# Edge layers of a graph network: weighed rows laid out with the body's slots innermost, and empty second halves of bodies not gathered

**Trace summary.** How to read it: one execution, slowest core, us unless ns; L and a number is a source line. 1 busy time by engine, 2 the same in 40 slices (tenths; PEclk the granted TensorE clock), 3 DMA queues, 4 the chain that set the end, 5 groups by cost and what they waited for, 6 DMA issues and landing times. The chain is left out here.

```text
span 10209.5 us, 223970 instructions
## 1 busy us (share of the span) xinstructions
PE 6767.8 (66%) x64938; PEld 5493.8 (54%) x64939; DVE 7705.1 (75%) x22255; ACT 5835.6 (57%) x12496; POOL 6571.3 (64%) x5757
## 2 busy tenths in 40 slices
PE   3893986366665666656666478778878877466665
PEld 2882985255554555545555355555555533466664
DVE  9779776477776777767777699989989931577776
ACT  4224226366664666646666389979979920355543
POOL 0777750277776777767777568768858811666665
PEclk8555556578887787877888799999999988677777
DMA  0110115432322323223232312112212264222222
GB/s 23 54 45 15 59 41 197 146 51 53 52 53 45 51 53 52 53 44 51 53 52 52 49 47 59 52 47 59 52 46 59 55 208 165 47 46 46 46 46 44
DMA packets 422026, 630.49 MB, mean 62 GB/s; under 512 B 275527, under 2 KB 332321, under 8 KB 398217
## 3 DMA queue, kind: packets, MB, share of 16 engines
q0 software_dynamic: 192432, 385.10, 18.9%
q1 hardware_dynamic: 162096, 158.87, 5.0%
q10 hardware_dynamic: 67401, 85.32, 2.4%
HBM read 527.43 MB, written 103.02 MB: 62 GB/s over the span
## 5 line engine op out<-in xcount | busy, mean ns | idle before, releaser
L895 POOL DMA_INDIRECT l_land<-table,l_words x3744 | 3604.5, 963 | 1343.1 <-issue 1173.3
L1700 POOL DMA_INDIRECT ell<-gat_stage_pay,gat_stage_at x816 | 1695.6, 2078 | 248.7 <-issue 248.7
L1379 PE MATMUL left_product_ps<-k_w,messageT 128*128 128x128 f32 x5616 | 1053.3, 345 | 531.4 <-ACT messageT L1414 531.4
L1379 PEld LDWEIGHTS left_product_ps<-k_w,messageT 128*128 128x128 f32 x5616 | 888.4, 241 | 737.4 <-ACT messageT L1414 737.4
L2250 PE MATMUL rel_ps<-relation_parts,hot 128*128 128x128 bf16 x11328 | 833.1, 248 | 424.6 <-DVE hot L2349 424.6
L1797 ACT COPY gat_probT<-gat_ps 128x512 f32<-128x512 f32 (+1 forms) x2100 | 1016.8, 551 | 80.7 <-PE gat_ps L1740 63.4
L2250 PEld LDWEIGHTS rel_ps<-relation_parts,hot 128*128 128x128 bf16 x11328 | 812.7, 114 | 445.7 <-DVE hot L2349 445.7
L1373 PE MATMUL left_turned_ps<-ident,message 128*128 128x128 f32 x2808 | 560.0, 334 | 723.3 <-DVE message L1505 723.2
L244 POOL DMA_INDIRECT ell<-pay,position x816 | 842.0, 1032 | 291.4 <-issue 282.2
L1430 ACT ACTIVATE weighed<-kept,l_prob 128x128 f32 x2784 | 889.2, 391 | 59.1 <-ACT l_prob L961 59.1
L1373 PEld LDWEIGHTS left_turned_ps<-ident,message 128*128 128x128 f32 x2808 | 388.9, 174 | 822.4 <-DVE message L1505 818.9
(11 more groups left out here) (332 smaller groups left out, 15759.2 us busy)
## 6 DMA issues: line engine op xcount, KB each, us to landing
gcn_edges<-counts SPq DMA_DIRECT2D x50, 1600.0 KB, 8.4
l_land<-table,l_words POOLq DMA_INDIRECT x3744
rows<-low_dram SPq DMA_DIRECT2D x34, 1536.0 KB
counts<-pair_turned_sb ACTq DMA_DIRECT2D x12, 3200.0 KB, 9.4
logs<-pair_logs ACTq DMA_DIRECT2D x12, 3200.0 KB, 18.2
ell<-pay,position POOLq DMA_INDIRECT x816
ell<-gat_stage_pay,gat_stage_at POOLq DMA_INDIRECT x816
l_words<-ell SPq DMA_DIRECT2D x476, 8.0 KB
```

The lines of the kernel that those rows point to most:

```text
L895: pool.indirect_dma_start(self.land[:, p, s, :], None, table[:, :], bass.IndirectOffsetOnAxis(ap=self.words[:, p, s, 0:1], axis=0)).then_i ...
L1379: mm = pe.matmul(right_ps[:, k * H + j, :], messageT[:, k, j, :], k_w[:, :], start=True, stop=True)
L1700: pool.indirect_dma_start(c.ells[1][:, :], bass.IndirectOffsetOnAxis(ap=stage_at[n % 2][:, t:t + 1], axis=0), stage_pay[n % 2][:, t, :], N ...
```

**Timings so far.**

| | before |
|---|---|
| median of 3 runs | 10227.45 us (10224.87 to 10234.99) |
| the profiled execution, its time | 10211.38 us |
| its span in the trace | 10209.5 us |
| mean granted TensorE clock, share of full | 0.789 |
| VectorE busy | 7705.1 us (75%) |
| TensorE busy | 6767.8 us (66%) |
| GpSimd busy | 6571.3 us (64%) |
| ScalarE busy | 5835.6 us (57%) |

**Reference program.**

```python
# first edge layer, N_HOPS = 3
for _ in range(N_HOPS):
    h = agg[head]; t = agg[tail]                     # t: one gathered row per edge
    right = jnp.tanh(rel * t @ k_w)
    att = jnp.sum((h @ q_w) * right, axis=1)
    e = jnp.exp(att - seg_max[head])
    w = e / seg_sum[head]
    summed = jax.ops.segment_sum(w[:, None] * rel * t, head, num_segments=n)
    ...
# last edge layer, one pass
comp = ent_emb[src] + rel_emb[rel_id]                # one gathered row per edge
score = jnp.sum(comp * ent_emb[dst], axis=-1)
...
neigh = jax.ops.segment_sum(comp * norm[:, None], dst, num_segments=n_nodes)
return jnp.tanh(neigh @ neigh_w)
```

**Patch.** The tile `weighed` turns from [P, S, D] to [P, D, S] in both edge layers: ScalarE writes each slot's row with a step of 8 elements, and VectorE's sum over the 8 slots reads neighbours. The loops of SyncE and GpSimd over bodies go by blocks now, and the second half of a body is gathered only where the plan has one; which semaphore the second half counts on goes by the parity of second halves. The last, unscored body is no longer gathered; SyncE passes it on with nothing landed. In the first layer GpSimd reads the plan into registers once and its 25 block loops are unrolled. VectorE clears the second halves of the landing buffers once per layer. The diff, cut:

```diff
     def open(self, v):
+        self.nc.vector.memset(self.land[:, :, H:S, :], 0.0)
+        v.drain()
         for h in range(HALVES):
             v.sem_inc(self.rows_used[h], 2)
-    def in_pairs(self, eng, bodies, visit):
-        with eng.Fori(0, self.of_parity(bodies, 0)) as j:
-            visit(j * 2, j, 0)
-            with eng.If(j * 2 + 1 < bodies):
-                visit(j * 2 + 1, j, 1)
+    def each_body(self, eng, visit):
+        with eng.Fori(0, self.z.blocks) as b:
+            many, whole, first = self.block(eng, b)
+            seconds = self.second(eng, b)
+            with eng.Fori(0, many) as i:
+                visit(eng.snap((first + i)...), i < whole, seconds + i)
+    def by_parity(self, eng, n, visit):
+        with eng.If((n & 1) < 1):
+            visit(0)
+        with eng.If((n & 1) > 0):
+            visit(1)
     def feed(self, sp, hop, bodies, kinds_done=None):
...
-        def step(n, j, p):
-            for h in range(HALVES):
-                stand(sp, self.sp_turns, self.rows_in[p][h],
-                      (hop * self.of_parity(bodies, p) + j) * (16 * H) + 16 * H)
-                sp.sem_inc(self.rows_ready[h], 1)
-                if not h:
-                    self.pass_words(sp, base + n + 1)
...
+        def step(n, has_second, seconds):
+            def first_half(p):
+                stand(sp, self.sp_turns, self.rows_in[p][0],
+                      (hop * self.of_parity(bodies + (-1), p) + (n >> 1)) * (16 * H) + 16 * H)
+                sp.sem_inc(self.rows_ready[0], 1)
+            self.by_parity(sp, n, first_half)
+            self.pass_words(sp, base + n + 1)
+            s = hop * all_seconds + seconds
+            with sp.If(has_second):
+                self.by_parity(sp, sp.snap(s), lambda q: stand(sp, self.sp_turns, self.rows_in[q][1],
+                                                               (s >> 1) * (16 * H) + 16 * H))
+            sp.sem_inc(self.rows_ready[1], 1)
+            self.by_parity(sp, n, lambda p: go_on(n, p))
+        self.each_body(sp, step)
+        for h in range(HALVES):
+            sp.sem_inc(self.rows_ready[h], 1)
+        self.pass_words(sp, base + bodies)
...
+    def gather_by_plan(self, pool, hop, bodies, table, words):
...
+        for b, word in enumerate(words):
...
+            with pool.Fori(0, many) as i:
+                n = pool.snap(first + i)
+                def both(p):
+                    stand(pool, self.turns, self.words_ready, hop * (bodies + 2) + n + 1)
+                    stand(pool, self.turns, self.rows_used[0], hop * bodies + n + 1)
+                    half(p, 0, self.rows_in[p][0])
+                    with pool.If(i < whole):
+                        stand(pool, self.turns, self.rows_used[1], hop * bodies + n + 1)
+                        self.by_parity(pool, pool.snap(s0 + i), lambda q: half(p, 1, self.rows_in[q][1]))
+                self.by_parity(pool, n, both)
+            seconds = s0 + whole
...
-        V.tensor_reduce(part[:, :], weighed[:, :, :].rearrange("p s f -> p f s"), AX.X, ALU.add)
+        V.tensor_reduce(part[:, :], weighed[:, :, :], AX.X, ALU.add)
...
-        weighed = sb("weighed", [P, S, D])
+        weighed = sb("weighed", [P, D, S])
...
                         last = nc.scalar.activation(
-                            weighed[:, s, :], kept[:, bass.ds(n % 2, 1), s, :].rearrange("p a d -> p (a d)"),
+                            weighed[:, :, s], kept[:, bass.ds(n % 2, 1), s, :].rearrange("p a d -> p (a d)"),
                             ACT.Copy, scale=soft.prob[:, s, :])
```

More of the change, by code:

```diff
@@ L849, in of_parity @@
         return (bodies + (1 - p)) >> 1
-    def in_pairs(self, eng, bodies, visit):
-        with eng.Fori(0, self.of_parity(bodies, 0)) as j:
-            visit(j * 2, j, 0)
-            with eng.If(j * 2 + 1 < bodies):
-                visit(j * 2 + 1, j, 1)
+    def each_body(self, eng, visit):
[3 more added lines that the diff above has]
+            with eng.Fori(0, many) as i:
+                visit(eng.snap((first + i).with_bounds(min_val=0, max_val=self.z.bodies - 1)), i < whole, seconds + i)
+    def by_parity(self, eng, n, visit):
[3 more added lines that the diff above has]
+            visit(1)
     def load_words(self, sp, body, p):
@@ L868, in feed @@
         base = hop * (bodies + 2)
+        all_seconds = self.all_second(sp)
         self.load_words(sp, 0, 0)
@@ L871, in feed, with go_on @@
         self.load_words(sp, 1, 1)
-        def step(n, j, p):
-            for h in range(HALVES):
-                stand(sp, self.sp_turns, self.rows_in[p][h],
-                      (hop * self.of_parity(bodies, p) + j) * (16 * H) + 16 * H)
-                sp.sem_inc(self.rows_ready[h], 1)
-                if not h:
-                    self.pass_words(sp, base + n + 1)
+        def go_on(n, p):
             if kinds_done:
@@ L882, in step @@
             self.load_words(sp, n + 2, p)
-        self.in_pairs(sp, bodies, step)
+        def step(n, has_second, seconds):
[11 more added lines that the diff above has]
+            self.by_parity(sp, n, lambda p: go_on(n, p))
@@ L885, in feed @@
+        self.each_body(sp, step)
+        for h in range(HALVES):
+            sp.sem_inc(self.rows_ready[h], 1)
+        self.pass_words(sp, base + bodies)
+        last = sp.snap(bodies + (-1))
+        self.by_parity(sp, last, lambda p: go_on(last, p))
         self.pass_words(sp, base + bodies + 1)
     def gather_all(self, pool, hop, bodies, table):
[L889 to L897, removed]
@@ L899, in gather_all, with half, step @@
-        self.in_pairs(pool, bodies, step)
+        all_seconds = self.all_second(pool)
+        def half(p, h, landed):
+            for s in range(h * H, (h + 1) * H):
+                pool.indirect_dma_start(
+                    self.land[:, p, s, :], None, table[:, :],
+                    bass.IndirectOffsetOnAxis(ap=self.words[:, p, s, 0:1], axis=0)).then_inc(landed, 16)
+        def step(n, has_second, seconds):
+            s = hop * all_seconds + seconds
+            def both(p):
+                stand(pool, self.turns, self.words_ready, hop * (bodies + 2) + n + 1)
+                stand(pool, self.turns, self.rows_used[0], hop * bodies + n + 1)
+                half(p, 0, self.rows_in[p][0])
+                with pool.If(has_second):
+                    stand(pool, self.turns, self.rows_used[1], hop * bodies + n + 1)
+                    self.by_parity(pool, pool.snap(s), lambda q: half(p, 1, self.rows_in[q][1]))
+            self.by_parity(pool, n, both)
@@ new lines, in gather_all, with read_plan, half, both @@
+        self.each_body(pool, step)
+    def read_plan(self, pool):
+        return [pool.value_load(self.plan[0:1, b:b + 1], min_val=1, max_val=(1 << 31) - 1)
+                for b in range(self.z.blocks)]
+    def gather_by_plan(self, pool, hop, bodies, table, words):
+        most = self.z.bodies
+        def half(p, h, landed):
+            for s in range(h * H, (h + 1) * H):
+                pool.indirect_dma_start(
+                    self.land[:, p, s, :], None, table[:, :],
+                    bass.IndirectOffsetOnAxis(ap=self.words[:, p, s, 0:1], axis=0)).then_inc(landed, 16)
+        seconds = hop * self.all_second(pool)
+        for b, word in enumerate(words):
+            halves = word & ((1 << HALF_BITS) - 1)
+            many = pool.snap(((halves + 1) >> 1).with_bounds(min_val=1, max_val=most))
+            whole = pool.snap((halves >> 1).with_bounds(min_val=0, max_val=most))
+            first = pool.snap((word >> HALF_BITS).with_bounds(min_val=0, max_val=most))
+            s0 = pool.snap(seconds)
+            with pool.Fori(0, many) as i:
+                n = pool.snap(first + i)
+                def both(p):
+                    stand(pool, self.turns, self.words_ready, hop * (bodies + 2) + n + 1)
+                    stand(pool, self.turns, self.rows_used[0], hop * bodies + n + 1)
+                    half(p, 0, self.rows_in[p][0])
+                    with pool.If(i < whole):
+                        stand(pool, self.turns, self.rows_used[1], hop * bodies + n + 1)
+                        self.by_parity(pool, pool.snap(s0 + i), lambda q: half(p, 1, self.rows_in[q][1]))
+                self.by_parity(pool, n, both)
+            seconds = s0 + whole
@@ L1337, in _ @@
                 all_bodies = stream.total(pool)
+                words = stream.read_plan(pool)
                 with pool.Fori(0, HOPS) as hop:
@@ L1343, in _ @@
                     stand(pool, stream.turns, stream.table_in, hop * z.stored + z.stored)
-                    stream.gather_all(pool, hop, pool.snap(all_bodies + 1), c.table)
+                    stream.gather_by_plan(pool, hop, pool.snap(all_bodies + 1), c.table, words)
             @block.tensor
@@ L2197, in composed_attention @@
         product = sb("l3_product", [P, S, D])
-        weighed = sb("weighed3", [P, S, D])
+        weighed = sb("weighed3", [P, D, S])
         h_now = sb("h_now", [P, D])
```

**Estimate beforehand.** GpSimd's gather queue was taken to bound the first edge layer, VectorE the last. Savings of 114 us in three hops and 60 us in the last layer made 174 us, 10,053 us; predicted 10,055 us, between 9,950 and 10,190 us.

**Effect.** The edit saved 0.55% of the run time.

The changed kernel takes 10,165.97 us (median of 8 runs, 10,160.2 to 10,181.19), the kernel before beside it 10,224.28 us (8 runs): a ratio of 0.9945, 95% interval 0.9934 to 0.9955. It is faster by 58 us, about a third of the 172 us that were forecast.

What follows compares the result with a forecast made beforehand.

Steps and rivals of the forecast that it cites:

- the mechanism that the forecast named: First edge layer: GpSimd's gather queue bounds it; each halved body spares four gathers, 5.0 us, partly lost waiting for indices.
- one term of the sum: Three hops: skipped halves, less GpSimd's standing, and the dropped unscored body were to save 114 us.
- The step that failed: Hops, after each halved body: GpSimd waits about 2.2 us for indices, leaving 2.8 of 5.0 us; 34 us a hop.
- The number of odd blocks: Blocks with an odd number of halves, each giving one halved body a hop: estimated at about 12 of 25.
- The body that was gathered at the end of each hop and never scored: End of each hop: dropping its 10 us of gathers saves only about 4, as the last scored body's chain is exposed.
- The faster sum hidden behind the gathers: First edge layer: VectorE's quicker sum over slots stays hidden behind GpSimd's gathers there; no saving was counted.
- The last layer, 60 us forecast: Last layer, paced by VectorE: faster sum saves 0.77 us for each of 116 bodies, 89 us; 60 us stay after ScalarE.
- The deduction of a third for ScalarE: Last layer: a third taken off the 89 us in case ScalarE's 388 ns activations grow with the stepped write.
- New conditionals on GpSimd, the way to slower: Hops: conditionals and waits no longer hidden under gathers; two 0.85 us pauses a body give about 10,640 us; slower 0.10.

**Why the forecast was too high by 114 us.**

The forecast was 172 us faster; 58 us were measured. The direction was right, and so was the mechanism that the forecast named; one term of the sum was far too large, and two smaller losses in the hops were not in it.

**The main cause: a halved body saves GpSimd 5.0 us of gathers and costs it 4.2 us of standing.** A halved body is the last body of a block with an odd number of halves, of which only four gathers are issued now. In both kernels SyncE passes on the indices of the next body only when the rows of the current body's first half have landed. With eight gathers a body, 5 us of gathers of the second half were still to be issued when the fourth had ended, and hid the chain: in the first hop of the kernel before, the indices were passed on a median of 3.4 us before the next body's first gather started. With four, GpSimd has nothing to do. Behind the 13 halved bodies of the first hop it stands 58.8 us, 54.9 us more than the usual 0.30 us each; 52 gathers spared are 65 us. Moving the passing of indices ahead of the wait for the rows, and nothing else, made the changed kernel 111 us faster and cut these stops to 17.7 us a hop.

**The step that failed** was "GpSimd stands about 2.2 us behind every halved body, and 2.8 us are left". This wait for landed rows and passed indices was seen, but its length was read from the first body of a hop, from the end of the fourth gather to VectorE's start (2.10 us by the rows; the forecast took 2.2). It has three parts, and two were wrong. The rows took 3.12 us to land, not the 1.6 us of that first body: about half of the slots that a halved body gathers are empty (248 of 512 on average), and all their indices point at one row. With the empty slots spread over 128 rows the landing took 1.53 us and the kernel was 78 us faster. And from the passing of the indices to GpSimd's next gather 1.03 us go by, which a release of VectorE doesn't show. 0.37 us are SyncE's own. The sum is 4.52 us, or 4.2 us more than the usual 0.30, against the 2.2 us read. So each hop should have gained 13 times 0.8, about 10 us, where the forecast had 34 us for 12 bodies: 24 us a hop, 72 of the 114 us. The number of odd blocks, 12 estimated, was 13: no matter.

**What else a hop lost.** The body that was gathered at the end of each hop and never scored is gone; that was forecast at 4 us of its 10. In the first hop the 60 gathers fewer made 75 us, the stops behind halved bodies took 54.9, other stops 6.7 more than before (16.3 against 9.6 us), and the gathers' own time grew by 6 ns each, 5 us. That leaves 8 us, and 8.8 us were measured from the first to the last gather of the hop. From the last gather to the next hop's first it then took 76.7 us instead of 71.5, which fits what the unscored body had hidden: by that it was worth 4.8 us, about as forecast. So the first hop is 3.6 us shorter, where 38 us were forecast; the three together are 13 us shorter (3,693.2 for 3,706.6 us), not 114. The other stops and the longer gathers, some 12 us in the first hop, had no term in the forecast, and what causes them was not traced further. The first hop also starts 8 us later, at 2,037.6 us instead of 2,029.5. With the skipped halves alone it was 2,038.4 us and with the layout alone 2,030.4, so it goes with the skipped halves. In the trace of the changed kernel GpSimd reads the 25 words of the plan from 1,987.8 to 2,001.5 us, and its next transfers start at 2,002.7 us instead of 1,995.4: 7.3 of the 8 us.

**The faster sum hidden behind the gathers, worth nothing in the hops.** Nearly right: with the layout alone the three hops were 14.8 us shorter, 0.04 us a body of the 0.70 us that the sum lost, 11 us of it in gathers that took 4 ns less each.

**The last layer, 60 us forecast.** The layout alone shortened it by 36 us, the whole change by 41. A reduction along the line was put at 1.15 us for 1,024 elements, from one of 3,200 elements that takes 3.49 us; it takes 1.22 us, so 0.70 us a body and not 0.77 were saved. The deduction of a third for ScalarE was too small: its activations grew from 388 to 500 ns, and the wait for them from 0.52 to 0.79 us a body. 0.70 less 0.27 is 0.43 us a body, 50 us; the other 9 to 14 us were not traced further. The skipped halves gave nothing here (the last layer was 1 us longer with them alone), because GpSimd has slack in it.

**New conditionals on GpSimd, the way to slower.** They cost nothing that shows: between gathers of one body, and at most body boundaries, the idle time is 0.30 us as before. Nor is the 1.03 us from passed indices to the next gather theirs: at the one long stop in a hop of the kernel before, 6.35 us, it was 1.02 us.

**The parts by themselves.** The layout alone gives 59 us, the skipped halves alone 22, both together 58. The two intervals and the change of chip between the comparisons allow for an error of some 20 us, so whether the parts hinder each other is left open. What is settled is that the skipped halves give little as long as GpSimd stands behind them, and that with the two repairs (indices passed on before the rows are waited for, empty slots spread over 128 rows) the change comes to 0.9813 of the time of before (0.9797 to 0.9830), while the same two repairs on the kernel before give 1.0002.

**What to carry to other kernels.**

When work is taken out of a queue that never stands, look for what was released while that work ran: every signal that came "early enough" behind it now has its full chain in the open, and each link of the chain (landing, the passing engine, the start of the waiting engine) has to be sized at the place where the work goes, not at the first one in the trace. A signal that doesn't need the event it stands behind should be ahead of it; here that was one line moved, and it was worth more than the change. And the items that a change treats specially are special in other ways too: the halved bodies are ends of blocks, and that is where two thirds of the empty slots lie.

**What the runs showed of the hardware.**

- A gather of 128 rows of 512 B at the end of a halved body lands 1.5 us after its instruction's end when the empty slots' rows differ. Where the empty slots all ask for the same row of HBM, it was a mean of 3.12 and up to 7.3 us (510 of 512 slots empty), and spreading the same reads over 128 rows brought it back to 1.53 us. The instruction itself takes 0.95 us in either case, so its duration gives no hint of this. Before the change there were late rows too (7.9 us at the first half of the first block's last body), and nothing stood long for them but at the one stop of 6.35 us in a hop.
- A sum over 8 elements that lie 512 B apart takes 1,916 ns for 1,024 elements, over 8 neighbours 1,220 ns. A ScalarE activation of 128 elements takes 388 ns writing neighbours and about 500 ns writing with a step of 32 B, but four in a row grew only from 1.28 to 1.40 us, since they overlap. The Trainium skill, page "SBUF — State Buffer", section "Door 1: The DMA port swizzle", says that accesses which stay in one 16-byte line go at full bandwidth and that each crossing to a new line pays. By that rule both the old read and the new write should pay, and the traces agree in direction: 0.70 us for the read of 1,024 elements, 0.11 us for the write of 128.
